# A state-space block with a routed expert layer: the state's term of y from high and low parts in two fp32r passes, the parts made by POOL

**Profile.** One profiled execution on the slowest core, in us unless ns is written; L12 is line 12 of the kernel. 1 busy time (PEld: TensorE's weight loads), 2 busy tenths in 40 slices (PEclk: granted clock), 3 DMA queues, 4 the chain that ended last, 5 costly groups with the idle time before them and its releaser, 6 DMA issues.

```text
span 578.8 us, 8146 instructions
## 1 busy us (share of the span) xinstructions
PE 565.6 (98%) x2370; PEld 388.2 (67%) x2370; DVE 383.0 (66%) x937; ACT 304.3 (53%) x619; POOL 242.8 (42%) x313
## 2 busy tenths in 40 slices
PE   6979999999999999999999999999999999999996
PEld 6747676667666775667756667667766667566763
DVE  4978576774867658656676766677486774865543
ACT  3963374834557354752648337492465734475332
POOL 4337515263172531645424651526417263172540
PEclk9989999999999999999999999999999999999999
DMA  7464325432255421554234532443325532155320
GB/s 258 161 203 147 127 74 172 165 134 102 78 187 193 151 76 69 190 188 161 73 112 146 191 128 74 157 157 137 123 74 191 182 120 99 49 195 202 137 82 18
DMA packets 28891, 79.34 MB, mean 137 GB/s; under 512 B 3120, under 2 KB 9648, under 8 KB 28592
## 3 DMA queue, kind: packets, MB, share of 16 engines
q1 hardware_dynamic: 28128, 78.53, 39.4%
q10 hardware_dynamic: 720, 0.30, 0.2%
HBM read 75.67 MB, written 3.15 MB: 136 GB/s over the span
## 4 chain that ended last, share of the span: by engine, by line
PE 94%; DMA 2%; ACT 2%; DVE 1%; issue 1%; POOL 0%; SPq 0%; PEldq 0%; DVEq 0%; ACTq 0%; POOLq 0%
PE bank L1195 38%; PE bank L1030 12%; PE bank L1032 12%; PE bank L1031 12%; PE bank L1138 5%; PE bank L1122 2%; PE bank L1142 2%; PE bank L1147 2%; PE bank L1092 1%; PE bank L1106 1%; PE bank L1114 1%; PE bank L1101 1%; PE bank L1093 1%; DMA cwb<-cw_rows 1%; DMA cw_rows<-cws 1%
## 5 line engine op out<-in xcount | busy, mean ns | idle before, releaser
L1195 PE MATMUL bank<-prod,dn 128*128 128x512 f32 x512 | 248.4, 595 | 0.0
L968 DVE TENSOR_TENSOR prod<-bank,cwb 128x512 f32<-128x512 f32 x256 | 171.7, 682 | 89.6 <-ACT bank L689 81.9
L689 ACT ACTIVATE bank<-bank 128x512 f32<-128x512 f32 x264 | 146.7, 580 | 50.1 <-PE bank L1032 48.7
L1030 PE MATMUL bank<-xl,up_hi 128*128 128x512 f32 x264 | 147.7, 560 | 3.7 <-DVE prod L968 3.4
L1195 PEld LDWEIGHTS bank<-prod,dn 128*128 128x128 f32 x512 | 96.0, 190 | 56.7 <-issue 41.8
L1032 PE MATMUL bank<-xh,up_hi 128*128 128x512 f32 x264 | 104.2, 395 | 0.0
L1031 PE MATMUL bank<-xh,up_lo 128*128 128x512 f32 x264 | 103.7, 393 | 0.0
L517 POOL TENSOR_TENSOR mix<-decay,smask 128x512 f32<-128x512 f32 x32 | 41.9, 1310 | 132.2 <-DVE smask L898 132.1
L506 POOL TENSOR_TENSOR spread_hi<-upper,da_hi 128x512 fp32r<-128x512 f32 x32 | 34.7, 1085 | 94.5 <-DVE da_lo L817 94.5
L1030 PEld LDWEIGHTS bank<-xl,up_hi 128*128 128x128 f32 x264 | 50.0, 189 | 30.7 <-issue 19.0
L1031 PEld LDWEIGHTS bank<-xh,up_lo 128*128 128x128 f32 x264 | 50.1, 190 | 23.5 <-issue 20.4
(11 more groups left out here) (140 smaller groups left out, 748.5 us busy)
## 6 DMA issues: line engine op xcount, KB each, us to landing
cwb<-cw_rows SPq DMA_DIRECT2D x127, 512.0 KB, 4.2
x_tok<-x SPq DMA_DIRECT2D x8, 256.0 KB, 2.8
dn<-w_down SPq DMA_DIRECT2D x2, 1024.0 KB, 12.0
x_res<-x_t SPq DMA_DIRECT2D x8, 256.0 KB, 2.6
out<-S SPq DMA_DIRECT2D x8, 256.0 KB, 4.4
landing<-w_up SPq DMA_DIRECT2D x3, 512.0 KB, 9.2
cw_rows<-cws SPq DMA_DIRECT2D x16, 64.0 KB, 2.1
prod<-w_up SPq DMA_DIRECT2D x1, 512.0 KB, 7.3
```

Source lines behind the costliest of these rows:

```text
L689: act.activation(hid[:, :], hid[:, :], ACT.Silu).then_inc(u_read.sem, 1)
L968: dve.tensor_tensor(prod[:, p % DEPTH, :], u_bank(b, p)[:, :], cwb[:, i % BLOCKS, k % 2, :], ALU.mult)\
L1030: pe.matmul(out_, lhs_hi, rhs_lo, start=start, stop=False)
L1195: pe.matmul(bank[Y_BANK][:, :], dn[:, k, :], prod[:, p % DEPTH, :], start=False, stop=(p == NP))\
```

**Timings so far.**

- time, median of 3 (lowest, highest): 581.11 us (580.78, 582.49)
- profiled execution: time, span: 580.77 us, 578.8 us
- granted TensorE clock, mean: 0.997
- PE busy: 565.6 us (98%)
- DVE, ACT, POOL busy: 383.0 (66%), 304.3 (53%), 242.8 (42%) us
- chain that ended last, by engine: PE 94%, DMA 2%, ACT 2%, DVE 1%, issue 1%
- state product, L1142: instructions, each: 48, 379 to 435 ns
- POOL product `yg` 128x256, L540: mean: 731 ns
- POOL memset of `state` 128x768, L478, at 2.83 us: 0.74 us

**Computes.**

```python
def step(states, inp):
    cd, dh = inp
    return (cd[:, :, None, None] * states + dh, states)
_, all_states = jax.lax.scan(step, init, (chunk_decay, delta_h))
y_inter = jnp.einsum('bcihn,bchpn->bcihp', C_exp, all_states)
y_inter = y_inter * (decay_from_start[..., None] * SSD_SCALE)
return (y_intra + y_inter).reshape(Bsz, T, H, P)
...
x = x + s * g        # s: the state-space layer, g: silu of the expert layer
```

**Modification.** C is kept as one tile `c_pair` with its high (fp32r-rounded) part in rows 0 to 63 and the rest in rows 64 to 127. The state is kept as `s_pair`, its high part in both row halves, and `s_low`, its low part in rows 0 to 63 over zeros. The fp32 product becomes two fp32r passes into the same bank: `c_pair` with `s_low`, and `c_pair` with `s_pair`. POOL makes all parts: two operations per block for C at slot 7, and three per state (j = 0 to 2) between the gating product of chunk j and the scaling. POOL's decay of the state for chunk j + 1 moves to the end of chunk j. A memset of `s_low` is added at the start.

```diff
--- before.py
+++ after.py
@@ -143,6 +143,8 @@
         yg = sb("yg", [P, 2, DI])
         ygt = sb("ygt", [P, 2, DI])
         state, state_d = sb("state", [P, J - 1, DI]), sb("state_d", [N, J - 2, DI])
+        c_pair = sb("c_pair", [P, T], F32R)
+        s_pair, s_low = sb("s_pair", [P, J - 1, DI], F32R), sb("s_low", [P, J - 1, DI], F32R)
 
         prod = sb("prod", [P, DEPTH, T])
         shared = sb("shared", [P, T], F32R)
@@ -184,7 +186,7 @@
         DOWN_SLOT = [2, 3, 4, 4, 6, 7, 7, 9, 11, 12, 12, 13, 15, 16, 16, 18, 19, 20, 20, 20, 24, 24, 24, 25, 26,
                      27, 30, 31, 31, 32, 33, 35, 35]
 
-        WHEN = {"cum": [4], "taps": [2, 3, 3, 4, 4, 5], "xc": [5, 7], "spread": [32, 32, 33, 33], "decay": [6], "stats": [12],
+        WHEN = {"c_parts": [7], "cum": [4], "taps": [2, 3, 3, 4, 4, 5], "xc": [5, 7], "spread": [32, 32, 33, 33], "decay": [6], "stats": [12],
                 "xn": [15], "xl": [16], "dt": [22], "dt_exp": [23], "dt_rest": [31], "route": [22, 23],
                 "sigmoid": [23, 24, 25, 26, 27, 27, 28]}
 
@@ -273,6 +275,7 @@
         ss_ready, rs_ready = signal("y_square_sum_ready", J), signal("y_rstd_ready", 3 * J)
         yg_ready, ygt_ready = signal("gated_y_ready", J), signal("gated_y_t_ready", J)
         stated_ready, state_ready = signal("state_decayed", J), signal("state_ready", J)
+        c_pair_ready, s_parts_ready = signal("c_parts_ready", 2), signal("state_parts_ready", 3 * (J - 1))
         s_kept = signal("s_kept", J)
 
         readers = {"xnt": xl_ready, "tok": btd_ready, "conv": xraw_ready, "bc": ct_ready, "cum": cum_kept,
@@ -305,7 +308,7 @@
 
             eng.sem_inc(s_passed, 1)
 
-        CONSTANTS = 10
+        CONSTANTS = 11
 
         UP_HIGHS_LATER, UP_LOWS_LATER = [4, 6], [3, 6, 9]
 
@@ -465,7 +468,7 @@
         @block.gpsimd
         def _(pool):
             for s in (var_ready, rstd_ready, xw_ready, mix_ready, yg_ready, rs_ready, stated_ready,
-                      spread_ready):
+                      c_pair_ready, s_parts_ready, spread_ready):
                 s.start(pool)
 
             pool.memset(ident[:, :], 0.0).then_inc(s_const, 1)
@@ -476,7 +479,8 @@
             pool.memset(bt[:, :], 0.0).then_inc(s_const, 1)
             pool.memset(ct[:, :], 0.0).then_inc(s_const, 1)
             pool.memset(state[:, :, :], 0.0).then_inc(s_const, 1)
-            pool.wait_ge(s_const, 8)
+            pool.memset(s_low[:, :, :].bitcast(F32), 0.0).then_inc(s_const, 1)
+            pool.wait_ge(s_const, 9)
             pool.affine_select(out=ident[:, :], in_=ident[:, :], compare_op=ALU.not_equal, fill=1.0, base=0,
                                pattern=[[-1, P]], channel_multiplier=1).then_inc(s_const, 1)
             pool.affine_select(out=upper[:, :], in_=upper[:, :], compare_op=ALU.is_ge, fill=0.0, base=0,
@@ -522,22 +526,45 @@
                                        xdt[:, q, :].rearrange("p (h n) -> p h n", h=H),
                                        decay[:, j, :, P - 1:P].to_broadcast([P, H, HP]), ALU.mult).then_inc(xw_ready.sem, 1)
 
+                def decay_state(j):
+
+                    grown_ready.wait(pool, b)
+                    state_ready.wait(pool, b, j - 1)
+                    pool.tensor_tensor(state_d[:, j - 1, :].rearrange("p (h n) -> p h n", h=H),
+                                       state[0:N, j - 1, :].rearrange("p (h n) -> p h n", h=H),
+                                       grown[0:N, 1, j, :].unsqueeze(2).to_broadcast([N, H, HP]), ALU.mult)\
+                        .then_inc(stated_ready.sem, 1)
+
+                def state_parts(j):
+
+                    state_ready.wait(pool, b, j)
+                    filled["y"].wait_previous(pool, b, j + 1)
+                    for half_ in range(2):
+                        pool.tensor_scalar(s_pair[half_ * N:(half_ + 1) * N, j, :], state[0:N, j, :], 1.0, None, ALU.mult)\
+                            .then_inc(s_parts_ready.sem, 1)
+                    s_parts_ready.wait(pool, b, 3 * j + 1)
+                    pool.tensor_tensor(s_low[0:N, j, :], state[0:N, j, :], s_pair[0:N, j, :].bitcast(F32), ALU.subtract)\
+                        .then_inc(s_parts_ready.sem, 1)
+
+                yield WHEN["c_parts"][0]
+                ct_ready.wait(pool, b)
+                filled["y"].wait_previous(pool, b)
+                pool.tensor_scalar(c_pair[0:N, :], ct[0:N, :], 1.0, None, ALU.mult).then_inc(c_pair_ready.sem, 1)
+                c_pair_ready.wait(pool, b, 0)
+                pool.tensor_tensor(c_pair[N:2 * N, :], ct[0:N, :], c_pair[0:N, :].bitcast(F32), ALU.subtract)\
+                    .then_inc(c_pair_ready.sem, 1)
+                c_pair_ready.wait(pool, b, 1)
                 yield from chunk_inputs(0)
                 yield from chunk_inputs(1)
                 for j in range(J):
                     q = j % 2
                     yield SLOT["y"][j] + 1
-                    if 0 < j < J - 1:
-
-                        grown_ready.wait(pool, b)
-                        state_ready.wait(pool, b, j - 1)
-                        pool.tensor_tensor(state_d[:, j - 1, :].rearrange("p (h n) -> p h n", h=H),
-                                           state[0:N, j - 1, :].rearrange("p (h n) -> p h n", h=H),
-                                           grown[0:N, 1, j, :].unsqueeze(2).to_broadcast([N, H, HP]), ALU.mult)\
-                            .then_inc(stated_ready.sem, 1)
                     y_ready.wait(pool, b, j)
                     sz_ready.wait(pool, b, j)
                     pool.tensor_tensor(yg[:, q, :], y[:, q, :], half(sz, b)[:, j, :], ALU.mult).then_inc(rs_ready.sem, 1)
+                    if j + 1 < J:
+                        rs_ready.wait(pool, b, 3 * j)
+                        state_parts(j)
                     ss_ready.wait(pool, b, j)
                     apart(pool)
                     pool.tensor_scalar(sse[:, j:j + 1], ss[:, j:j + 1], 1.0 / DI, RMS_EPS, ALU.mult, ALU.add)\
@@ -547,6 +574,8 @@
                     rs_ready.wait(pool, b, 3 * j + 2)
                     pool.tensor_scalar(yg[:, q, :], yg[:, q, :], rs[:, j:j + 1], None, ALU.mult).then_inc(yg_ready.sem, 1)
                     if j + 2 < J:
+                        if j + 1 < J - 1:
+                            decay_state(j + 1)
                         yield from chunk_inputs(j + 2)
                 pool.sem_inc(stated_ready.sem, 2)
 
@@ -1138,8 +1167,10 @@
                         last = pe.matmul(ps[:, h * HP:(h + 1) * HP], mix[:, q, h, :], xdt[:, q, h * HP:(h + 1) * HP],
                                          start=True, stop=True)
                     if j:
-                        state_ready.wait(pe, b, j - 1)
-                        last = pe.matmul(ps[:, DI:2 * DI], ct[:, t], state[:, j - 1, :], start=True, stop=True)
+                        c_pair_ready.wait(pe, b)
+                        s_parts_ready.wait(pe, b, 3 * j - 1)
+                        pe.matmul(ps[:, DI:2 * DI], c_pair[:, t], s_low[:, j - 1, :], start=True, stop=False)
+                        last = pe.matmul(ps[:, DI:2 * DI], c_pair[:, t], s_pair[:, j - 1, :], start=False, stop=True)
                     last.then_inc(filled["y"].sem, 1)
                     if j + 1 < J:
                         wait_bank(pe, b, "delta", j, alone)
```

**Outcome.** Run time went down by 0.9%.

| | before | after |
|---|---|---|
| time, median (lowest, highest) | 581.66 us (580.78, 582.49), 4 runs | 576.43 us (576.34, 576.53), 4 runs |
| profiled execution: time, span | 580.77 us, 578.8 us | 576.34 us, 574.6 us |
| granted TensorE clock, mean of the profiled execution | 0.997 | 0.999 |
| PE busy | 565.6 us | 560.4 us |
| POOL busy | 242.8 us | 326.9 us |

The ratio is 0.991 (95% interval 0.9893 to 0.9928): 5.2 us less. The forecast was 576.6 us.

What follows compares the result with a forecast made beforehand. TensorE was taken to bound the kernel. From 581.1 us, less 6.0 for the state products, plus 1.0 for waits and weight loads, plus 0.5 for the start: 576.6 us, range 574.6 to 579.8.

Steps and rivals of the forecast that it cites:

- TensorE bounds the kernel, so a shorter product shortens it: Whole kernel: TensorE busy 565.6 of 578.8 us, 94% of the chain of waits, under 9 us waiting for other engines.
- The size of the gain: 24 state products on TensorE: 0.25 us saved each, 6.0 us, less about 1 us for second wait and weight loads.
- the price of the pair: Two 256-column fp32r passes on TensorE: about 0.12 us each, 0.24 together, against 0.49 for the fp32 product.
- The microsecond that was taken off as a guess: TensorE: about 1 us lost to the second wait ahead of the pair and to weight loads with fewer columns to hide behind.
- POOL delivers the parts of the states in time: Last state product, the tightest: state written by 276.5 us, read at 282.9; POOL's operations fit with some 3 us left.
- the counted way to the slower side: Parts late to most state products behind POOL's gating and waits: 0.5 us at each of 24, about 588 us; slower 0.06.
- The single operation: One of POOL's three operations before the last state product, put at 0.6 us each.
- The start costs 0.5 us: Kernel start: the ninth memset delays constants TensorE waits for, up to 0.7 us lost; 0.5 us in the sum.
- POOL has room, so its operations on C cost nothing: POOL, 42%, has room for about nine half-height operations and two on C per sequence; no cost for C in the sum.

**Why the prediction was right, and by how much of its reasoning.**

The main cause of the gain is TensorE's time on the state's product. From the first head product to the delta product it takes 1.13 us with the two fp32r passes and 1.32 to 1.33 us with the fp32 product, and there are 24: 4.6 us. With the fp32 product alone put back into the changed kernel, a block took 69.22 us instead of 68.62, 0.20 us for each of its three products, and the span at a like mean clock (0.996 to 0.997) rose from 576.2 to 580.8 us. But the change as a whole is worth about 3 us, not the 5.2 us of the first comparison (581.66 to 576.43 us): a block takes 68.62 us where the kernel before took 68.98, at a granted clock of 1.00, and there are eight; measured again the changed kernel took 577.94 us beside 581.0 us, ratio 0.9937 (0.9922 to 0.9952). The balance of spans at a clock of 0.997 closes: 578.8 us before (the lower group of its spans, 578.6 to 579.3), less 4.6 for the product, plus 1.6 that POOL's work on C costs, plus about 0.3 for the later start behind the added memset, is 576.1, and 576.2 was measured.

- **TensorE bounds the kernel, so a shorter product shortens it.** Right. Putting back the product alone gave back its whole difference.
- **The size of the gain: 6.0 us, less 1 us for a second wait and for weight loads with less to hide behind.** Right within 10%. The step that was off is the price of the pair, put at half of two 512-column passes, 0.24 us. The second pass does hold TensorE for 0.12 us, the first for 0.20, so the pair takes 0.32 instead of 0.49, and the head products ahead of it give way 0.02 us earlier: 0.19 us saved where 0.25 was put. The microsecond that was taken off as a guess brought the term to 5.0 against 4.6 measured.
- **POOL delivers the parts of the states in time.** Right. The last ones of the block that was read were ready at 276.45 us and wanted at 280.29. TensorE waited for none, and the counted way to the slower side (0.5 us at each of 24 products) did not occur. The single operation was mis-sized, 0.85 us instead of 0.6 for the copy that rounds, but the slack covered it.
- **The start costs 0.5 us.** Right in kind; 0.2 to 0.5 us when the memset alone was taken off the start of the changed kernel and runs of one clock are compared.
- **POOL has room, so its operations on C cost nothing.** This is the step that failed: room on POOL was counted, and not whom POOL disturbs. POOL's two operations on C run beside VectorE's convolution taps, as soon as C is written and POOL is free, and not at the slot that the code names; the taps go from 859 to 1045 ns on average, and through ScalarE's silu and decays TensorE waits 0.23 us more in each of seven blocks. With these two operations held back until the decays were made, the taps were at 859 ns again, a block took 68.39 us instead of 68.62, and the span at a like clock (0.997, 0.995 to 0.996) fell from 576.2 to 574.6 us. This loss of 1.6 us was left out of the sum.
- **The clock.** The sum took it as equal. The kernel's start has an idle stretch of TensorE of 3.1 us, after which the granted clock may fall to its lower level and take 1.7 us, and before that a second place, read as the clock's first rise, that costs about 1.4 us of span in some executions. The four runs of the changed kernel in the first comparison had clocks of 0.999 to 1.000, free of that fall; the runs of the kernel before on record with their clock, 40 of them, all had 0.992 to 0.997. With twelve products that add zeros put into the stretch of both kernels, the fall was gone in the profiles of both, and the best runs are 3.0 us apart (577.4 to 577.6 against 574.4 to 574.6 us of span). So some 2 us of the first difference are the clock's, and they happened to stand where the overlooked 1.6 us would have shown.

The forecast of 576.6 us is therefore well founded in its largest term, and its nearness to 576.43 is luck: two terms that it did not have, 1.6 us lost beside the taps and some 2 us of clock gained, cancelled. The repeat, 577.94 us, also lies in the forecast's range of 574.6 to 579.8.

What stays open is whether the later start, which is part of the change, makes the fall rarer. Among kernels that start TensorE after eight memsets, none of 46 runs had a mean clock of 0.999 or more in an unfilled start; among those that start after nine, 10 of 38 did. On one chip the later start alone, added to the kernel before, gave 3 of 12 beside 0 of 23. This speaks for it, but the runs were made on several chips and are uneven (4 of 4, 1 of 6, 3 of 12, 2 of 10, 0 of 6), so it was not settled.

The Trainium skill's page "SBUF — State Buffer", section "Who interferes with whom", says that a VectorE instruction with two inputs in SBUF contends with a POOL instruction that reads SBUF, while one with at most one SBUF input, outside the two-port modes, does not. The trace agrees: the taps, with two inputs in SBUF, slowed from 859 to 1045 ns, and the product with the expert weights, one of whose inputs is in PSUM, took 0.68 us beside POOL's copy of C and 683 ns on average. The experiment shows that the taps slow because POOL's work on C runs beside them; that the shared access to SBUF is the reason is the page's account, which no run here tests apart. Both sides grew: POOL's rounding copy of C took 1.89 us, and 1.49 when it ran away from the taps.

**What to carry to other kernels.**

In this kernel, work given to an engine with room was not free, because it slowed an instruction of another engine for which TensorE waits: look in the trace at what runs next to the new instruction, and place it by a wait on the thing it must follow, because a slot in program order did not hold the engine back. A difference of half a per cent is compared over a stretch of the traces in which the granted clock is the same, here from block to block; and where a start has an idle stretch of TensorE, the clock of every run belongs beside its time.

**What the runs showed that had not been expected.**

- One unchanged program takes 574.4, 576.2 or 577.4 us of span, at mean clocks of 1.000, 0.997 and 0.992. In other runs one mean clock goes with two spans: with the memset taken off the start, 0.997 goes with 575.8 to 576.0 and with 577.4 to 577.5 us. The steps come from the first 45 us; from there to the end the two profiled executions of the changed kernel keep their distance to within 0.1 us.
- The Trainium skill's page "TensorE: Matmul & The Clock Gate", section "What's actually happening", says that the number of products that one kernel runs at the low clock differs from run to run. The traces here agree in kind: the same five fp32 products of 128 columns at the start took 2.50 us in one profile, and 1.38 to 1.41 us in the eight others.
- POOL's one-input copy with rounding to fp32r (64x256, 848 ns) is slower than its two-input subtraction (728 ns), and its fp32 multiplication of the same size takes 608 ns. The rounding is not shown to be the reason: its one-input fp32 scaling of `yg` (128x256, 933 ns) is slower than its two-input product of the same size (730 ns) too.
